# Moving a reload behind another load, loading mask rows earlier, and writing others on GpSimd

**Profile.** How to read it: one execution, slowest core, us unless ns; L and a number is a source line. 1 busy time by engine, 2 the same in 40 slices (tenths; PEclk the granted TensorE clock), 3 DMA queues, 4 the chain that set the end, 5 groups by cost and what they waited for, 6 DMA issues and landing times.

```text
span 326.1 us, 9377 instructions
## 1 busy us (share of the span) xinstructions
PE 248.2 (76%) x3981; PEld 190.8 (59%) x3981; DVE 209.5 (64%) x356; ACT 160.3 (49%) x278; POOL 128.7 (39%) x136
## 2 busy tenths in 40 slices
PE   2859964547489887987989798889799786865773
PEld 1715853326258676766867685767578575633552
DVE  0207366964049986997897799779869972951220
ACT  1513307540336747484755657485748543671021
POOL 8420315240871518152742545171529423440300
PEclk9876895755989999999999999999999995989798
DMA  6985987797698438996997899699979956004301
GB/s 171 390 222 147 221 188 197 166 249 155 119 243 205 146 50 245 224 252 109 284 228 181 195 252 236 129 259 226 235 132 238 251 118 156 4 0 60 119 0 64
DMA packets 62360, 57.60 MB, mean 177 GB/s; under 512 B 27008, under 2 KB 47536, under 8 KB 62190
## 3 DMA queue, kind: packets, MB, share of 16 engines
q1 hardware_dynamic: 62062, 56.78, 73.5%
q0 software_dynamic: 256, 0.22, 0.2%
HBM read 17.79 MB, written 8.92 MB: 82 GB/s over the span
## 4 chain that ended last, share of the span: by engine, by line
PE 35%; SPq 16%; DVE 13%; DMA 13%; issue 10%; ACT 7%; POOL 4%; ACTq 0%; POOLq 0%; DVEq 0%
DMA o_t<-o_rows 10%; PE psum L1065 10%; SPq L299 7%; PE psum L1075 6%; PE psum L1035 6%; ACT diag L611 6%; SPq L406 5%; PE psum L1019 3%; DVE o_rows L790 3%; PE psum L1116 3%; DMA gram<-part_l 3%; SPq L373 3%; PE psum L1085 2%; DVE z L761 2%; DVE row_max L758 2%
## 5 line engine op out<-in xcount | busy, mean ns | idle before, releaser
L611 ACT ACTIVATE diag<-z_t 32x512 f32<-32x512 f32 x128 | 80.2, 626 | 25.5 <-DVE z_t L778 23.0
L483 POOL TENSOR_TENSOR z<-z,row_inv 128x512 f32<-128x512 f32 x32 | 34.3, 1074 | 117.8 <-DVE row_inv L771 117.8
L600 ACT ACTIVATE z<-z 128x512 f32<-128x512 f32 x32 | 20.2, 631 | 73.7 <-DVE z L761 73.7
L1035 PE MATMUL psum<-diag,keys_v 128*16 128x128 f32 x1024 | 36.8, 293 | 18.8 <-ACT diag L611 18.6
L1019 PE MATMUL psum<-gram 98*32 98x32 bf16 x2048 | 38.4, 246 | 14.2 <-DMA gram<-part_l 6.4
L1019 PEld LDWEIGHTS psum<-gram 98*32 98x32 bf16 x2048 | 35.2, 158 | 20.8 <-issue 12.6
L1065 PE MATMUL psum<-o_t,w_mod 128*128 128x256 f32 x128 | 33.2, 418 | 16.7 <-DMA o_t<-o_rows 15.5
L1035 PEld LDWEIGHTS psum<-diag,keys_v 128*16 128x16 f32 x1024 | 28.1, 112 | 27.7 <-ACT diag L611 18.7
L1065 PEld LDWEIGHTS psum<-o_t,w_mod 128*128 128x128 f32 x128 | 26.1, 209 | 23.9 <-DMA o_t<-o_rows 18.1
L790 DVE COPY o_rows<-psum 128x512 f32<-128x512 f32 x32 | 33.5, 1048 | 7.1 <-PE psum L1035 6.6
L997 PE MATMUL psum<-x_t,w_mod 128*128 128x256 f32 x128 | 34.9, 433 | 0.4 <-DVE w_mod L897 0.4
(11 more groups left out here) (115 smaller groups left out, 326.7 us busy)
## 6 DMA issues: line engine op xcount, KB each, us to landing
gram<-part_h SPq DMA_DIRECT2D x48, 264.0 KB, 5.7
gram<-part_m SPq DMA_DIRECT2D x32, 264.0 KB, 7.3
gram<-part_l SPq DMA_DIRECT2D x16, 264.0 KB, 8.0
x_in<-in_x_dram SPq DMA_DIRECT2D x8, 512.0 KB, 5.3
keys_dram<-keys SPq DMA_DIRECT2D x32, 128.0 KB, 5.8
keys_v<-keys_dram SPq DMA_DIRECT2D x8, 512.0 KB, 3.5
o_t<-o_rows SPq DMA_DIRECT2D x32, 128.0 KB, 4.2
out_dram<-out_sb SPq DMA_DIRECT2D x8, 512.0 KB, 4.5
```

The source lines that it names most:

```text
L483: pool.tensor_tensor(z[:, b], z[:, b], row_inv[:, b, :].unsqueeze(2).to_broadcast([P, GC, 32]), ALU.mult).then_inc(norm_done, 1)
L611: act.activation(diag[r, b, :, r], z_t[r, b], ACT.Copy).then_inc(diag_done, 1)
L1035: last = mm(psum[32 * c:32 * c + D, OB + n % 2, P * r:P * (r + 1)], keys_v[:, s.par, :, c * GC + n * 4 + r], diag[:, n % 2, c * 4 + r, :], ...
```

**Timings so far.**

| what | value |
|---|---|
| time, median of 3 runs | 335.21 us (329.67 to 338.76) |
| profiled execution, its own time | 327.81 us |
| its span | 326.1 us |
| PE busy | 248.2 us (76%) |
| DVE busy | 209.5 us (64%) |
| ACT busy | 160.3 us (49%) |
| POOL busy | 128.7 us (39%) |
| queue q1, share of 16 DMA engines | 73.5% |
| chain that ended last: PE / SyncE's issuing / DVE / DMA | 35% / 16% / 13% / 13% |
| largest single part of that chain | DMA o_t<-o_rows, 10% |

**Reference program.**

```
kx = modulated_linear(x, s, k_aff_w, k_aff_b, k_w, k_b).reshape(B, N, H, D)
q = k = v = kx                                             # H = 16, D = 16
scores = einsum('bnhd,bnjd->bnhj', q, k) / sqrt(D)
A = softmax(scores, axis=-1)
out = einsum('bnhj,bnjd->bnhd', A, v).reshape(B, N, F)
x = x + modulated_linear(out, s, o_aff_w, o_aff_b, o_w, o_b)
x = x + clip(modulated layer 1 of x)
x = x + up(relu(down(x))) + x                              # low rank, gated by the condition
U = (mu @ W_dec + b_dec).reshape(B, IN_DIM + 1, K)         # decoder, K = 30
x = x + x @ (U[:, :-1] @ V) + U[:, -1] @ V
```

**Change tried.** The values' reload (`keys_v<-keys_dram`) becomes a function of its own and is issued behind the step's `o_t` transfers, where it stood before them (and before `decoder_in` in step 0). The mask rows of the second `gram` buffer are loaded in the set-up, after the store of the rows, where they stood in step 0 ahead of the parts. Those of the first buffer are written by two GpSimd copies behind the first residue, where four transfers stood. On VectorE the middle and low parts of step 0 are split directly behind the high one.

```diff
             def spread(a):
 
-                evacuated, read, split, stored = 4 * (a.i + 1), CH * (a.i - 1), a.i + 1, 64 * (a.uses + 1)
+                evacuated, read, split = 4 * (a.i + 1), CH * (a.i - 1), a.i + 1
                 sp.wait_ge(keys_ev, evacuated)
...
                 wait(sp, g_mm, read)
-                if a.i == 1:
-                    sp.wait_ge(su_u, UCH)
-                    mask_rows(1)
                 for c, done in (("h", h_done), ("m", m_done), ("l", l_done)):
...
                     sp.wait_ge(su_rows_ev, 3)
                     sp.dma_start(rows_dram, row_sb[0:B, :]).then_inc(st_rows, 16)
+                    sp.wait_ge(mask_done, 2)
+                    sp.wait_ge(su_u, UCH)
+                    mask_rows(1)
+            def load_values(a):
+
+                read, stored = CH * (a.i - 1), 64 * (a.uses + 1)
                 sp.wait_ge(st_keys[a.par], stored)
                 wait(sp, av_mm, read)
                 sp.dma_start(keys_v[:, a.par, :, :], keys_dram[a.par].rearrange("q j t d g -> (q j t) d g"))\
...
                                      o_rows[32 * t:32 * t + D].rearrange("p h x g -> p h (x g)")).then_inc(ld_o, 16)
+                if "P" in stages:
+                    load_values(following(s))
+                if "B" in stages:
                     load_gates(s)
...
-            sp.wait_ge(mask_done, 2)
-            mask_rows(0)
             sp.wait_ge(part_pads, 3)
             spread(Step(0, 0, 0))
+            load_values(Step(0, 0, 0))
             decoder_out()
...
             residue(Step(0, 0, 0))
+            pool.wait_ge(r1_done, 1)
+            for side in range(2):
+                wait(pool, mask_placed, side)
+                rows = mask[96:98, side, :].rearrange("p (t n) -> p t n", t=NB)
+                pool.tensor_copy(gram[96:98, 0, side, :, :, 0:N], rows.unsqueeze(1).to_broadcast([2, H, NB, N]))\
+                    .then_inc(mask_placed, 1)
+            pool.wait_ge(mask_placed, 2)
             pool.wait_ge(su_dem, 2)
             pool.memset(diag[:, :, :, :], 0.0).then_inc(diag_zero, 1)
...
             split_high(first)
+            split_middle(first)
+            split_low(first)
             dve.wait_ge(ld_w, 16 * 4)
...
             dve.tensor_scalar(aff_t[:, 2, :], psum[:, 1, 0:F], GAIN, None, ALU.mult).then_inc(su_aff, 1)
-            split_middle(first)
-            split_low(first)
             prepare_a(following(first))
...
                 if s.i == 0 and n == 0:
-                    pe.wait_ge(ld_mask[0], 16 * 2 * NB)
+                    pe.wait_ge(mask_placed, 2)
```

More of the change, by code:

```diff
@@ L199, in cond_resid_kernel @@
         mask_done = sem("mask_done")
+        mask_placed = sem("mask_placed")
         ld_mask = [sem(f"ld_mask{p}") for p in range(2)]
```

**Estimate beforehand.** SyncE's order was taken to bound the kernel where the change acts. Gaining 9 to 10 us alone gave 325.5 us; a 7 to 9 us set-up slip left 2 us: 333.0 us, 8 in 10 between 324.5 and 340.0.

**Effect.** New time over old: 1.0144, so slower.

| what | before | changed |
|---|---|---|
| median of 20 runs each | 334.60 us | 335.56 us |
| ratio to the kernel before, 95% interval | | 1.0144, 1.0090 to 1.0199 |
| profiled execution, its own time | 327.81 us | 334.13 us |
| its span | 326.1 us | 332.4 us |
| first row maximum of step 0 starts (VectorE) | 47.10 us | 55.24 us |

A forecast was written before the change was run, and what follows sets the result against it.

The forecast's parts named there:

- SyncE's new order: In step 0, less waiting and mask issue on SyncE's queue would bring the first output projection 9 to 10 us earlier.
- The hold-up itself: In the set-up, GpSimd's two copies, 14 us, would hold up VectorE, so TensorE's set-up chain slips 7 to 9 us.
- The first two terms: On SyncE's queue, the 5.4 us wait for stored keys and 2.80 us of mask issue ahead of step 1's parts go.
- The third term: On SyncE's queue, 2.84 us of mask issue ahead of step 0's parts goes away.
- the later steps simply follow the first projection: After step 0, all later steps would come earlier with the first projection, giving about 325.5 us if nothing else moved.
- the slower alternative: Hold-up as long as both copies, parts about 1 us later in six steps: 343 us; chance 0.17 of over 2% slower.

**Why the prediction missed.**

The prediction was 333.0 us, a small gain of 2 us, from two large opposite terms: SyncE's new order was to bring the first output projection 9 to 10 us forward, and GpSimd's copies were to take 7 to 9 us of it back. The measured change was 1.44% slower (1.0090 to 1.0199), about 4.8 us. The time of 335.56 us lies inside the stated 324.5 to 340.0, but the direction was missed: the first output projection moved 2.73 us back (from 94.50 to 97.23 us) where some 2 us forward was expected.

**The main cause is GpSimd's two copies.** They take 7.53 and 7.89 us in the set-up. Two VectorE operations beside them were stretched: the low part of step 0 took 7.91 us in place of 1.23, and the first copy of the output weight 7.18 us in place of 0.38. TensorE waited 8.81 us for that weight, and the first row maximum of step 0 slipped from 47.10 to 55.24 us. With the mask rows loaded by transfers again, and all else as changed, the first output projection started 8.59 us earlier (88.64 in place of 97.23 us) and the kernel took 0.9973 of the time before (0.9914 to 1.0031). With the same copies on ScalarE the low part took 1.23 us, and the kernel 0.9820 of the time before (0.9717 to 0.9922). On the kernel before, with step 0's split in one row, the copies alone made it 3.4% slower (1.0299 to 1.0383).

**The hold-up itself was forecast rightly.** The sign was in the trace of before: a memset of 4096 elements took GpSimd 3.51 us, and a VectorE operation of 32 elements beside it took 2.45 us and ended with it. Twice the elements, twice over, gave an estimate of 14 us of copies and a slip of 7 to 9 us; 15.48 us and 8.1 us were measured. The operation that TensorE then waited for, the copy of the output weight, was not among those that the prediction named. The Trainium skill's page "SBUF — State Buffer", in its section "Who interferes with whom", says that GpSimd shares one pair of ports with VectorE, that whichever begins first keeps the pair for its whole instruction, and that a VectorE operation with two inputs in SBUF waits for a GpSimd operation that reads SBUF, as one in a two-port mode does. The trace agrees: the low part has two such inputs and took 7.91 us beside the copy, 1.23 us without it. The Trainium skill's same section lists ScalarE's ports as shared with no other engine, which agrees with the low part's 1.23 us beside ScalarE's copies.

**The step that failed is the size of SyncE's gain.** The prediction counted three terms: the 5.4 us for which the queue waited for the stored keys, as time that goes away in full, 2.80 us of mask issue ahead of the parts of step 1, and 2.84 us of mask issue ahead of those of step 0. They add up to 11.0 us, and it took 9 to 10 of them. The trace of before showed the wait, but not what the queue would do without it. In the changed kernel the decoder's reload was issued right behind the parts of step 1, its second issue then took 6.69 us in place of 2.37, and the data landed 8.5 to 9.3 us behind the issue in place of 4.2 to 5.2. The first two terms can be seen without the copies, in the changed kernel with the first buffer's mask rows loaded by transfers. There the reload's issue began 8.3 us earlier than before (66.27 against 74.56 us), just the 8.2 us of these two terms, but ended only 4.1 us earlier (73.32 against 77.40 us), and the first output projection came 5.86 us earlier. The third term gave nothing in the changed kernel: TensorE had waited 2.56 us for step 0's low part before its first scores, and now, held up by the copies, it began them at 52.45 us without any wait for the parts. So the sum is a loss: 5.86 us gained and 8.59 us taken by the copies leave the projection 2.73 us later than before.

**A second step held only in part: that the later steps simply follow the first projection.** With the mask rows loaded by transfers the projection came 5.86 us earlier, yet the kernel gained only 0.27% (0.9 us), and its interval excludes the 0.982 that 5.86 us would give. With the copies on ScalarE it came 4.98 us earlier and the kernel gained 1.8%, about 6 us, so there the steps did follow. In the changed kernel 2.73 us of about 4.8 us stood at the projection, and the cause of the rest is open. The profiles show where it can lie: behind the projection the changed kernel took 235.2 us to the end and the one before 231.6 us, and 2.3 us of that difference is one step of 31.7 us at a granted TensorE clock of 0.95, where the same step before took 29.4 us at 1.00:

```profile
217.10:248.90 31.80, 27.76 (x485) 22.11 (x485) 24.23 (x41) 18.39 (x33) 12.74 (x14) 0.95 0.87 196
```

Here the columns are window, length, busy times of TensorE, its weight loads, VectorE, ScalarE and GpSimd, granted clock, DMA share and GB/s. TensorE's own busy time grew by 1.6 us of these 2.3 (27.76 against 26.11 us), so the lower clock costs time in the step. That the change causes such drops is not shown. This step was the long one, 31.7 to 34.7 us, in all six profiled executions other than that of the kernel before, whatever they changed, and that one execution, of 327.81 us, was quicker than all 20 runs of its kernel. Nor does a run's mean clock order the times: the quickest run of the changed kernel, of 330.75 us, had 0.862, and its profiled one, of 334.13 us, 0.889.

**The move of the values' reload did not cost what the slower alternative supposed.** That alternative had the reload, now beside the next step's transfers, delay the parts by about 1 us in each of six steps. With the reload back in front in all steps, and the copies kept, the kernel was no quicker, 1.0260 (1.0188 to 1.0331), and the first projection came 1.4 us later. With it late in step 0 only, it took 1.0081 (1.0007 to 1.0154), which overlaps the changed kernel's interval, so a cost of some tenths of a microsecond in later steps is neither shown nor ruled out. Nor do the parts land 1 us later: over all steps the medians from issue to landing are 5.9, 7.7 and 7.8 us for the high, middle and low parts, against 5.7, 7.3 and 8.0 us before.

**What to carry to other kernels.**

Before a long copy goes to GpSimd, look in the trace for VectorE operations that end together with a GpSimd one: here 15.48 us of copies in idle GpSimd time cost 8.1 us of the set-up, while ScalarE made the same copies in 13.95 us and VectorE's neighbouring operations kept their lengths. A wait that stands ahead of a transfer isn't a gain of its own length: ask what the transfers issued before it still have to do, since here the issue itself then took 6.69 us in place of 2.37. And a gain at one point of a dense kernel should be read at the end as well, stage by stage with the granted clock, and against more than one execution: the one profile of the kernel before was quicker than all of its 20 runs.

**What the runs showed of the hardware.**

- A transfer of 240 KB issued by SyncE right behind the twelve transfers of the parts (264 KB each) held the queue for 6.69 us in the changed kernel, for 6.42 us with the mask rows loaded by transfers and for 7.59 us with the copies on ScalarE. Behind a wait for the stored keys the same one took 2.37 us before and 2.42 us with the reload back in front.
- A copy of 2 x 8192 bfloat16 elements took GpSimd 7.53 to 7.89 us and ScalarE 7.01 to 7.03 us.
- TensorE's granted clock fell in the middle of a dense stretch. In the changed kernel TensorE waited 2.29 us for the attention's rows and began the output projection at 217.14 us; from 218 to 220 us the clock was 0.50, the lower level of 1.2 GHz, and the projection took 5.41 us in place of 3.72. The length of that wait does not decide it. Two steps earlier, at 157.25 us, the same wait was as long, 2.29 us, and the projection took 3.72 us; a wait of 1.90 us was followed by 5.41 us in the kernel with the mask rows loaded by transfers, and one of 1.89 us by 3.72 us in the kernel before:

```profile
157.25 3.72 PE L1078 MATMUL psum<-o_t,w_mod 128*128 128x256 f32 x16 [2.29 <-DMA o_t<-o_rows]
...
217.14 5.41 PE L1078 MATMUL psum<-o_t,w_mod 128*128 128x256 f32 x16 [2.29 <-DMA o_t<-o_rows]
```

The table of the stretch around 217.14 us, for TensorE alone (window, length, busy time and instructions, granted clock, DMA share, GB/s):

```profile
212.00:216.00 4.00, 2.85 (x14) 1.00 0.80 118
216.00:218.00 2.00, 0.86 (x4) 0.98 0.85 269
218.00:220.00 2.00, 2.00 (x7) 0.50 1.04 319
220.00:222.00 2.00, 2.00 (x8) 0.67 0.98 266
222.00:224.00 2.00, 2.00 (x69) 1.00 1.17 340
```
